# Head of a fused attention and FFN kernel: a mean product moved ahead of the first scores, loads reordered, conversions moved between VectorE and GpSimd

## The edit

Before unit 0, M 1 goes ahead of the first scores on TensorE (with four small filler matmuls before it) and no longer behind them. The loads of the second group of q and k weights are issued ahead of the rows of x and the mask, and the later loads change their order. VectorE takes the low halves of q ahead of the statistics of block 0, and the statistics of block 1 stand right behind them; those of block 3 and the low half of q weights 2 come one or two units later. The mask bias of tile 0 and the low half of q weights 1 are made on GpSimd, ahead of its first power and behind the powers of unit 0. The whole diff:

```diff
--- before.py
+++ after.py
@@ -126,9 +126,10 @@
 }
 
 PREPARE_LO = {
-    0: [("centre", 1), ("stats", 0, 1), ("wq", 1), ("stats", 0, 2)],
-    1: [("centre", 2), ("stats", 0, 3), ("wq", 2)],
-    2: [("centre", 3)],
+    0: [("centre", 1), ("stats", 0, 2)],
+    1: [("centre", 2)],
+    2: [("stats", 0, 3), ("centre", 3)],
+    3: [("wq", 2)],
     5: [("wq", 3), ("lora", 0)],
     9: [("mask", 1)],
     10: [("xT", 1, 0)],
@@ -147,8 +148,8 @@
 }
 
 POWERS = {
-    0: [("stats", 0, 1), ("stats", 0, 2)],
-    1: [("stats", 0, 3), ("wk", 3)],
+    0: [("stats", 0, 1), ("stats", 0, 2), ("wq", 1)],
+    1: [("wk", 3), ("stats", 0, 3)],
     13: [("stats", 1, 0), ("stats", 1, 1)],
     15: [("stats", 1, 2)],
     17: [("stats", 1, 3)],
@@ -178,7 +179,7 @@
 }
 
 
-WARM = [6, 11, 0, 0]
+WARM = [6, 11, 0, 4]
 WARM_IN = {}
 HALVES_FIRST = []
 EXPS_FIRST = []
@@ -498,12 +499,17 @@
                 sp.dma_start(wk_raw[:, 0, LO, :, :], Wk[:, 0, :, :]).then_inc(loaded["wk0"], 16)
                 for c in range(C):
                     sp.dma_start(xT_raw[:, LO, c, :], xT[0, :, c, :]).then_inc(xT0_loaded[c], 16)
+                sp.dma_start(wq_raw[:, 1, LO, :, :], Wq[:, 1, :, :]).then_inc(loaded["wq1"], 16)
+                sp.dma_start(wk_raw[:, 1, LO, :, :], Wk[:, 1, :, :]).then_inc(loaded["wk1"], 16)
                 sp.dma_start(xrow0[:, 0, 0:D], x_rows[0, :, 0, :]).then_inc(x0_loaded[0], 16)
                 sp.dma_start(mask_in[:, 0, :, :], mask_rows[0]).then_inc(loaded["mask0"], 16)
-                for g in range(1, G):
-                    sp.dma_start(wk_raw[:, g, LO, :, :], Wk[:, g, :, :]).then_inc(loaded[f"wk{g}"], 16)
-                    sp.dma_start(wq_raw[:, g, LO, :, :], Wq[:, g, :, :]).then_inc(loaded[f"wq{g}"], 16)
-                    sp.dma_start(xrow0[:, g, 0:D], x_rows[0, :, g, :]).then_inc(x0_loaded[g], 16)
+                sp.dma_start(wk_raw[:, 2, LO, :, :], Wk[:, 2, :, :]).then_inc(loaded["wk2"], 16)
+                sp.dma_start(xrow0[:, 1, 0:D], x_rows[0, :, 1, :]).then_inc(x0_loaded[1], 16)
+                sp.dma_start(wq_raw[:, 2, LO, :, :], Wq[:, 2, :, :]).then_inc(loaded["wq2"], 16)
+                sp.dma_start(xrow0[:, 2, 0:D], x_rows[0, :, 2, :]).then_inc(x0_loaded[2], 16)
+                sp.dma_start(wk_raw[:, 3, LO, :, :], Wk[:, 3, :, :]).then_inc(loaded["wk3"], 16)
+                sp.dma_start(wq_raw[:, 3, LO, :, :], Wq[:, 3, :, :]).then_inc(loaded["wq3"], 16)
+                sp.dma_start(xrow0[:, 3, 0:D], x_rows[0, :, 3, :]).then_inc(x0_loaded[3], 16)
                 sp.dma_start(wv_raw[:, LO, :, :], Wv).then_inc(loaded["wv"], 16)
                 sp.dma_start(ar_raw[:, 0:C, :], AR12[:, 0:C, :]).then_inc(loaded["ar"], 16)
                 sp.dma_start(ar_raw[:, C:C + 2, :], AR12[:, C + FC - 2:C + FC, :]).then_inc(loaded["ar"], 16)
@@ -941,6 +947,7 @@
                     stage(a)
                     if n < 2:
                         warm(WARM[2 + n])
+                stage(("M", 1))
                 for u in range(ALL_UNITS):
                     score(u)
                     if u < LAG:
@@ -948,7 +955,8 @@
                     if u >= LAG and u not in STAGES_FIRST:
                         transpose_probs(u - LAG)
                     for a in stages(u):
-                        stage(a)
+                        if a != ("M", 1):
+                            stage(a)
                     if u in STAGES_FIRST:
                         transpose_probs(u - LAG)
 
@@ -1717,9 +1725,9 @@
                 for c in range(C):
                     prepare(("xT", 0, c))
                 take(("K", 0))
+                take(("Q", 0, 0, WHOLE))
                 prepare(("stats", 0, 0))
-                take(("Q", 0, 0, WHOLE))
-                prepare(("mask", 0))
+                prepare(("stats", 0, 1))
                 for u in range(ALL_UNITS):
                     read_scores(u)
                     if u > 0:
@@ -1859,6 +1867,12 @@
                     pool.wait_ge(var_done, n)
                     nc.gpsimd.tensor_tensor(rstd[:, i, s:s + 1], var_eps[:, i, s:s + 1], minus_half[:, :], ALU.pow).then_inc(rstd_done, 1)
 
+                def mask_bias():
+
+                    pool.wait_ge(loaded["mask0"], 16)
+                    nc.gpsimd.tensor_scalar(bias[:, 0, :, :], mask_in[:, 0, :, :], 0, MASKED,
+                                            ALU.is_equal, ALU.mult).then_inc(bias_ready, 1)
+
                 def prepare(a, u=None):
 
                     what = a[0]
@@ -1945,8 +1959,9 @@
                 nc.gpsimd.memset(raw(vals_left[:, :, :, :]), 0.0)
                 nc.gpsimd.memset(raw(vals[:, :, :, :, :]), 0.0).then_inc(zeros, 1)
                 nc.gpsimd.memset(raw(ar[:, :, :]), 0.0).then_inc(zeros, 1)
+                mask_bias()
+                prepare(("wk", 1))
                 power(0, 0, 1)
-                prepare(("wk", 1))
                 prepare(("wk", 2))
                 for u in range(ALL_UNITS):
                     for a in POWERS.get(u, ()):
```

## The program it belongs to

```python
def xattn(queries, keys, values, mask, Wq, Wk, Wv, Wo):      # 16 heads of 32
    q = einsum('bsd,hdk->bhsk', queries, Wq)
    k = einsum('bsd,hdk->bhsk', keys, Wk)
    v = einsum('bsd,hdk->bhsk', values, Wv)
    attn = einsum('bhsk,bhtk->bhst', q, k) / sqrt(DK)
    attn = where(mask == 0, -inf, attn)
    o = einsum('bhst,bhtk->bhsk', softmax(attn), v)
    return einsum('bsd,ed->bse', concat_heads(o), Wo)

x = x + xattn(layernorm(x), ctx, ctx, mask, Wq, Wk, Wv, Wo)  # x (4, 2048, 512), 154 keys
x = x + ffn(layernorm(x), ...)   # 512 -> 2048 -> 512, each layer with 3 gated low-rank experts
```

## Baseline

| quantity | before |
|---|---|
| time, median of 3 runs | 353.69 us (353.62 to 353.84) |
| profiled execution: its own time / span of its slowest core | 353.39 us / 351.6 us (cores 349.1 to 351.6) |
| TensorE matmul busy | 335.8 us, 96% |
| VectorE busy | 263.6 us, 75% |
| ScalarE busy | 182.7 us, 52% |
| GpSimd busy | 144.0 us, 41% |
| chain that ended last | PE 71%, DVE 11%, ACT 6%, DMA 6%, issue 3% |
| granted TensorE clock, mean per core | 0.990 to 0.998 |

### One profiled run, no edit

The page is one execution under the profiler, slowest core; times in us unless marked ns, Lnnn a source line. Parts: engine busy times, 40 slices in busy tenths (PEclk is TensorE's granted clock), DMA queues, the critical chain, the costliest instruction groups (busy, mean ns, idle before and its releaser), DMA issues.

```text
span 351.6 us, 6018 instructions; the slowest of 8 cores (349.1 to 351.6 us)
## 1 busy us (share of the span) xinstructions
PE 335.8 (96%) x1925; PEld 291.1 (83%) x1925; DVE 263.6 (75%) x713; ACT 182.7 (52%) x509; POOL 144.0 (41%) x196
## 2 busy tenths in 40 slices
PE   8579998999999999999999999999999999999996
PEld 8467886778888787879779999899898998999884
DVE  3789699999978995558888669386684875856746
ACT  2768899999987899247734133222321333221120
POOL 9148958786764667056221600510603206200000
PEclk9989999999999999999999999999999999999999
DMA  6972807400003003205002000303004021020006
GB/s 139 284 280 55 181 7 240 121 2 0 1 3 116 9 3 119 59 2 172 17 0 62 2 0 10 115 0 125 0 0 124 2 84 41 0 65 2 0 2 239
DMA packets 14703, 23.56 MB, mean 67 GB/s; under 512 B 3568, under 2 KB 5872, under 8 KB 14192
## 3 DMA queue, kind: packets, MB, share of 16 engines
q1 hardware_dynamic: 14672, 23.17, 22.3%
HBM read 20.28 MB, written 2.10 MB: 64 GB/s over the span
## 4 chain that ended last, share of the span: by engine, by line
PE 71%; DVE 11%; ACT 6%; DMA 6%; issue 3%; SPq 1%; POOL 1%; DVEq 0%; ACTq 0%; POOLq 0%
PE banks L919 22%; PE banks L743 21%; PE banks L670 13%; PE banks L914 3%; DMA xT_raw<-xT 3%; DMA b_raw<-Bb 3%; DVE probs L1531 3%; PE banks L583 2%; ACT probs L1150 2%; PE banks L770 2%; PE banks L593 2%; PE banks L714 1%; DVE pT L1361 1%; DVE xnT L1361 1%; DVE stats L1418 1%
## 5 line engine op out<-in xcount | busy, mean ns | idle before, releaser
L919 PEld LDWEIGHTS banks<-w2s,hid 128*128 128x128 f32 x576 | 76.6, 189 | 2.7
L919 PE MATMUL banks<-w2s,hid 128*128 128x270 f32 x576 | 77.9, 289 | 0.0
L1251 ACT ACTIVATE hid<-hid_raw 128x512 fp32r<-128x512 f32 x32 | 20.2, 632 | 88.9 <-DVE hid_raw L1591 88.9
L1975 POOL TENSOR_TENSOR w_raw<-w_raw 128x256 f32<-128x256 f32 x28 | 24.6, 879 | 101.1 <-DMA w_raw<-Wf 90.1
L1709 DVE TENSOR_TENSOR xrow<-banks,xrow 128x540 f32<-128x540 f32 (+1 forms) x64 | 45.0, 710 | 17.3 <-PE banks L919 16.8
L1150 ACT ACTIVATE probs<-probs,neg_top 128x154 f32<-128x154 f32 x128 | 52.5, 419 | 4.0 <-DVE neg_top L1531 3.8
L743 PE MATMUL banks<-xops,w1s 128*128 128x512 f32 x210 | 53.1, 393 | 0.0
L743 PEld LDWEIGHTS banks<-xops,w1s 128*128 128x128 f32 x210 | 38.3, 188 | 7.4 <-DVE hid_raw L1591 0.3
L1531 DVE CUSTOM_DVE_ANT_0 probs<-banks,bias,rstd 128x154 f32<-128x154 f32 x128 | 40.7, 374 | 2.7 <-PE banks L583 1.2
L1929 POOL TENSOR_TENSOR normed<-probs,inv_total 128x512 f32<-128x512 f32 x32 | 33.5, 1048 | 21.9 <-DVE inv_total L1540 21.7
L583 PE MATMUL banks<-keys,qT 128*128 128x308 f32 x128 | 27.7, 327 | 6.2 <-DVE qT L1361 3.4
(11 more groups left out here) (163 smaller groups left out, 613.4 us busy)
## 6 DMA issues: line engine op xcount, KB each, us to landing
w_raw<-Wf SPq DMA_DIRECT2D x16, 512.0 KB, 4.3
out<-xrow SPq DMA_DIRECT2D x8, 256.0 KB, 2.2
wq_raw<-Wq SPq DMA_DIRECT2D x4, 256.0 KB, 9.9
wk_raw<-Wk SPq DMA_DIRECT2D x4, 256.0 KB, 9.9
xT_raw<-xT SPq DMA_DIRECT2D x4, 256.0 KB, 10.4
xrow<-x SPq DMA_DIRECT2D x4, 256.0 KB, 9.8
wv_raw<-Wv SPq DMA_DIRECT2D x1, 1024.0 KB, 13.5
xT_raw<-xT SPq DMA_DIRECT2D x1, 1024.0 KB, 7.2
```

The source lines that it names most:

```text
L919: done = pe.matmul(y_place(p, t, s)[:, half, 0:DZ // 2], rows, w2(p, i, b)[:, cols], start=(i == 0 and m == 0), stop=(i == 1 and m == 2))
L1975: nc.gpsimd.tensor_tensor(own[:, to, :], own[:, one, :], own[:, two_, :], op).then_inc(w1_sums, 1)
```

## Measured

About level: a run takes 0.44% more time than it did.

The change made the kernel slower: 354.99 us against 353.69 us in the median of 17 executions each, ratio 1.0044 (95% interval 1.0027 to 1.0061). Ratios and mean spans here are of undisturbed executions; for the kernel of the third experiment, where three of twelve were disturbed (353.69 us in the median of all), the time is given by its ratio. The profiled execution took 355.49 us, with a span of 353.7 us on its slowest core, core 1; the others lie at 349.7 to 352.3 us.

The account below looks back on a forecast made before the run. VectorE was taken to bound the start: 1.45 us off it (mask bias 0.76, low half of weights 0.69), plus 0.6 us less waiting, minus 0.4 us for GpSimd, about 1.6 us, giving 352.1 us, range 351.3 to 353.6.

Parts of the forecast that it names:

- what the start gives shifts everything behind it: Behind 50 us the attention engines, then TensorE, are full, so the start's gain of about 1.6 us should carry through.
- The price of the mask bias on GpSimd: At the start, moving the mask bias takes 0.76 us off VectorE, against 0.4 us allowed for GpSimd.
- a later first reading through GpSimd: First reading of scores: 0.4 us allowed, as GpSimd's two subtractions have the mask bias ahead and first power between them.
- TensorE does not bind at the start: The granted clock of 0.67 between 20 and 25 us may rise, but nothing is counted for it.
- The strongest way to the other side: Mask lands late, GpSimd holds bias and powers back over 2 us, first reading at 24 us: 354.5 us; slower given 0.09.
- The gain of the start: Roughly 16 to 42 us: about 1.6 us gained by the time k of group 1 is ready.
- the next long wait: After 10.06 us, ended by the load of b, which is issued earlier by as much as the start gains, about 1.6 us.
- 0.69 + 0.6: At the start: VectorE loses one low half of weights, 0.69 us, and M 1 ahead removes some 0.6 us of its wait.

Follow-up runs that it names:

- the third experiment: Changed kernel with both block 3's statistics and power and the mask bias of tile 0 put back; ratio 0.9972 to the kernel before, 352.6 us.

## Review

### Why the prediction was wrong

The forecast was 352.1 us, faster; the kernel took 354.99 us against 353.69, slower by 0.44%. Two parts of the change cost more than the start gave: the new place of block 3's statistics and power (1.20 us of the mean core, 1.04 us of the slowest), which is the main cause, and the mask bias on GpSimd (0.99 us of the slowest core, and nothing of the mean core, when it alone is put back). K 1 and K 2 are the products for k of head groups 1 and 2, Q 2 that for q of group 2; "mean core" and "slowest core" are spans, averaged over the executions.

1. **That what the start gives shifts everything behind it: this step failed.** It is the main cause. The change also puts the statistics of block 3 one unit later on VectorE, and their power behind the low half of k weights 3 on GpSimd; the forecast had no term for this. But the reading of unit 3's scores needs that power. In the changed kernel it waited 1.60 us for it on a core at full clock, the scores of unit 4 waited 1.28 us for q as a consequence, and the stretch from the scores of unit 3 to Q 2 lost 1.25 us in the median, where the change had been 0.77 us ahead. With only this part put back, the mean core fell from 351.03 to 349.83 us and the slowest from 353.31 to 352.27 us; made alone in the kernel before, it raised the mean core by 1.31 us and the time by 0.29% (interval 0.17 to 0.41%). The statistics and the power were always moved together. On all eight cores of the changed kernel the variance was ready before GpSimd began the low half, so there the order on GpSimd makes the wait.

2. **The price of the mask bias on GpSimd was mis-sized.** The forecast took 0.76 us off VectorE and allowed 0.4 us for a later first reading through GpSimd. On GpSimd the same 128x616 operation took 2.29 us, three times as long, and it stands ahead of three things that others wait for: the low halves for K 1 and K 2 and the first power. The Trainium skill (GPSIMD Engine Reference, 4.1 Engine selection) calls elementwise work with one input "roughly line-rate" there and with two inputs about two times slower than VectorE. The two-input figure agrees with this trace, 1.27 us against 0.69 us for 512 columns; the one-input figure does not for this int32 to bf16 form, and the measurement decides. The first reading of scores came at 19.7 us in the median of the cores before and at 21.2 us after: 1.5 us later, not 0.4. The forecast had read 21.5 us from the slowest core alone; five of the eight read at 19.4 to 19.9 us. With the mask bias alone put back on VectorE, TensorE's wait ahead of K 1 fell from 1.72 to 0.41 us in the median and the slowest core from 353.31 to 352.32 us, while the mean core stayed (351.03 and 351.15 us). That kernel still had the late power of unit 3; with both put back instead of block 3 alone, the slowest core fell by a further 1.19 us and the mean by 0.34 us. The new order of the loads, which also decides when the mask lands, was never put back by itself.

3. **That TensorE does not bind at the start, so that nothing is counted for its clock: this step failed on the slowest core.** There the mask landed at 18.5 us, K 1 waited 2.51 us, the granted clock was 0.63 from 20 to 25 us and 0.50 from 25 to 28, and K 1 and K 2 took 5.46 us, against 3.45 to 3.49 us on the changed kernel's cores at full clock; VectorE then waited 2.71 us for the scores of unit 1, and the two products stand in the chain of waits. The clock is not lower than before, though: its mean over all cores and executions was 0.9935 in the kernel before and 0.9949 in the changed one. What changed is where the low clock falls. Before, it fell between 16 and 25 us on seven of eight cores, and on the slowest core K 1 and K 2 did not stand in the chain, VectorE's statistics did. After, it fell on K 1 and K 2 on four cores, and on three at Q 2, after the waits of unit 3. Cores with a mean clock of 0.999 or more took 349.5 us before and 349.8 us after, cores with 0.990 or less 350.9 and 352.7 us. So a low clock goes with 1.4 us before and with 2.9 us after; that the clock alone makes this difference is not shown. Core 2 (timeline, then busy time and granted clock from 36 to 40 us):

```profile
36.14 4.58 PE L676 MATMUL banks<-xnT,wq 128*128 128x512 f32 x12 [0.32 <-DVE wq L1369]
```

```profile
36.00:40.00 4.00, 3.86 (x10) 3.10 (x11) 2.08 (x11) 3.31 (x11) 4.00 (x6) 0.57 0.34 73
```

Q 2 takes 4.58 us there, 3.04 us at the full clock. The Trainium skill (TensorE: Matmul & The Clock Gate, Part 1, "What's actually happening") says that the gate gives 1.2 or 2.4 GHz by how busy the engine has lately been; on the slowest core and on core 2 the traces agree, as the low clock follows waits of TensorE. With the mask bias alone put back on VectorE the cores' mean clock rose from 0.9949 to 0.9978. How much of the 0.99 us that the slowest core gained there is clock and how much the late first power was not separated.

4. **The strongest way to the other side was partly right.** It had the mask landing late, GpSimd held back, the first reading at 24 us and a time of 354.5 us. On the slowest core the mask did land late and the reading came at 22.8 us; but a time close to 354.99 us is partly luck, since about half of the slowest core's loss (1.04 us against 0.99 us) and nearly all of the mean core's came from unit 3, which it did not name.

5. **The gain of the start was real, and smaller.** In the changed kernel the scores of unit 0 came 0.54 us and those of unit 1 0.66 us earlier in the median. (The forecast's own rows, 20.13 us less 1.1 us, give 19.0 us for the first scores of the slowest core, not 19.3; they came at 18.5 us at the latest.) The load of b, which the forecast named as the next long wait, was issued 1.3 us earlier in the median (31.2 to 29.9 us) and no longer stood in the chain; the wait of unit 3 had taken its place. With both losses undone the kernel ran at 0.9972 of the kernel before (0.9955 to 0.9989), 1.0 us faster. The forecast's terms without the mask bias and without its allowance for GpSimd are 0.69 + 0.6 = 1.3 us. Which of q's low halves, M 1, the moved low half of weights and the order of the loads gives how much was not tested; the stretch from the scores of unit 3 to Q 2 was still 0.5 us longer than before the change (5.4 against 4.9 us).

For the slowest core the sum is this: 1.37 us slower with the change (351.94 to 353.31), 2.23 us faster again when both parts are undone (351.08), which is 0.86 us ahead of the kernel before; undone one at a time they give 1.04 and 0.99 us, 2.03 us together.

### What to carry to other kernels

When work is put off "by one unit", follow each of its results to the next instruction that needs it, on every engine in between: moving one block's statistics by a unit and its 0.56 us power behind a 1.3 us subtraction cost 1.2 to 1.3 us in the mean of the cores. Before moving an operation to another engine, ask what stands behind it in that engine's own order, and price it from a row of that engine. And where the slowest of eight cores is timed, read a wait on all of them: one edit here left the mean alone and still moved the maximum by 1 us.

### What the runs showed of the hardware

- The int32 to bf16 compare and multiply over 128x616 took 2.29 us on GpSimd and 0.76 us on VectorE; with the mask put back on VectorE in the changed kernel it took 0.65 to 1.28 us there, by core. GpSimd was subtracting beside it in the kernel before too, so what lengthens it stays open.
- One and the same product of 24 matmuls took 3.12 us at the full clock in the kernel before, 3.45 to 3.49 us at the full clock in the changed one, and 5.46 us where the granted clock was 0.63 and then 0.50.
- The arrival of the same loads differs between the cores of one execution: with the changed order GpSimd, which waited for the mask on all eight cores, began the mask bias between 14.7 and 18.6 us; the mask's load was issued between 5.8 and 10.2 us.
